# A gather ring of four hands of six chunks in place of three, in a graph layer with attention and experts

## The edit

`RING` has 24 slots of 1 KB a partition in place of 18. Fetch c goes to slot c mod 24, and waits for the product of chunk c - 24 in place of c - 18. There are four `gathered` semaphores, one for each held hand, counted in laps of the ring over the whole stage; before, they were counted in rounds. The rounds themselves, the order of the hands and of the attention between them, and all that VectorE does in the stage are as before. To make room, `W2H` and `W2L` and the second halves of `HFH` and `HFL` lie elsewhere in the expert stage, and VectorE waits for its own split of W1 before it scales W2.

```diff
     HAND = 6
     HANDS = 3
     RC = HANDS * HAND
+    HELD = 4
...
-        RING = sb("RING", [P, RC, C])
+        RING = sb("RING", [P, HELD * HAND, C])
...
-        W2H = sb("W2H", [P, NH, C], f32r)
-        W2L = sb("W2L", [P, NH, C], f32r)
...
         FW2 = sb("FW2", [P, NH, C])
-        HFH = sb("HFH", [P, 2, NH, BLK], f32r)
-        HFL = sb("HFL", [P, 2, NH, BLK], f32r)
+        HFH0 = sb("HFH0", [P, NH, BLK], f32r)
+        HFL0 = sb("HFL0", [P, NH, BLK], f32r)
+        W2H = sb("W2H", [P, NH, C], f32r)
+        W2L = sb("W2L", [P, NH, C], f32r)
+        HFH = [HFH0, sb("HFH1", [P, NH, BLK], f32r)]
+        HFL = [HFL0, sb("HFL1", [P, NH, BLK], f32r)]
...
-        gathered = [sem(f"gathered{h}") for h in range(HANDS)]
+        gathered = [sem(f"gathered{h}") for h in range(HELD)]
...
             def gather(c):
 
-                r, at = divmod(c, RC)
-                k = at % HAND
-                if r:
-                    pool.wait_ge(chunk_mm[k % 2], (c - RC) // 2 + 1)
+                lap, at = divmod(c, HELD * HAND)
+                if lap:
+                    pool.wait_ge(chunk_mm[c % 2], (c - HELD * HAND) // 2 + 1)
                 pool.indirect_dma_start(RING[:, at, :], None, xg_dram,
...
             def scale_w2():
                 dve.wait_ge(wb_done, 1)
+                dve.wait_ge(w1_split, 1 + TOPK)
...
             def hand(r, h, ks=range(HAND)):
+                lap, held = divmod(r * HANDS + h, HELD)
                 for k in ks:
                     s = k % 2
                     n = r * (RC // 2) + (h * (HAND // 2) + k // 2)
                     pe.wait_ge(sel_ready[s], n + 1)
                     pe.wait_ge(x_added[s], n)
                     if k == ks[0]:
-                        pe.wait_ge(gathered[h], r * (16 * HAND) + 16 * HAND)
-                    T.matmul(bank[6 + s][:, 0:C], SEL[:, k, :], RING[:, h * HAND + k, :], start=True, stop=True).then_inc(chunk_mm[s], 1)
+                        pe.wait_ge(gathered[held], (lap + 1) * 16 * HAND)
+                    T.matmul(bank[6 + s][:, 0:C], SEL[:, k, :], RING[:, held * HAND + k, :], start=True, stop=True).then_inc(chunk_mm[s], 1)
```

More of the change, by code:

```diff
@@ L796, in hidden @@
                         act.wait_ge(down_done[1], b - 1)
-                    for into in (HF[:, s, 0:width], HFH[:, par, n, 0:width]):
+                    for into in (HF[:, s, 0:width], HFH[par][:, n, 0:width]):
                         ins = act.activation(into, bank[s][:, 0:width], ACT.Gelu, bias=FB1[:, n // FJ, n % FJ:n % FJ + 1])
@@ L1290, in split_hidden @@
                     dve.wait_ge(gelu_done, b * NH + (n + 1))
-                    V.tensor_tensor(HFL[:, par, n, 0:width], HF[:, s, 0:width], HFH[:, par, n, 0:width].bitcast(f32),
+                    V.tensor_tensor(HFL[par][:, n, 0:width], HF[:, s, 0:width], HFH[par][:, n, 0:width].bitcast(f32),
                                     ALU.subtract).then_inc(hl_ready, 1)
@@ L1640, in down @@
                 rows = slice(u * P, (u + 1) * P)
-                products(bank[4 + u][:, 0:C], [(HFH[:, par, n, rows], HFL[:, par, n, rows], W2H[:, n, :], W2L[:, n, :])
+                products(bank[4 + u][:, 0:C], [(HFH[par][:, n, rows], HFL[par][:, n, rows], W2H[:, n, :], W2L[:, n, :])
                                                for n in range(NH)]).then_inc(down_done[u], 1)
```

## The computation

```python
def _L0_gnn_ref(X, edge_row, edge_col, edge_val, W, b):
    msgs = edge_val[:, None] * X[edge_col]
    h = jax.ops.segment_sum(msgs, edge_row, num_segments=N_NODES)
    return h @ W.T + b

xn = _layernorm(x, axis=-1)                        # x: 3125 x 256
x = x + _L0_gnn_ref(xn, src, dst, edge_weight, ...) + _L0_mix_ref(xn[None], ...)[0]
x = x + _L0_ffn_ref(_layernorm(x, axis=-1)[None], ...)[0]
return x
```

## Baseline

| | |
|---|---|
| median of 3 runs | 1122.39 us (1120.69 to 1122.65) |
| profiled execution | 1118.66 us, span 1116.9 us |
| busy: PE, DVE, POOL, ACT | 75%, 65%, 52%, 35% of the span |
| fetches into RING (L547, POOL) | x444, 424.6 us busy, mean 956 ns |
| idle of POOL just before them | 257.9 us |
| products with RING (L1456, PE) | x888, 306.4 us busy, from 252.7 to 930.3 us |
| additions to X (L1034, DVE) | x444, 188.6 us busy, idle before them 292.1 us |
| mean granted TensorE clock | 0.903 |

### Profiler output for the unedited kernel

The page is one execution under the profiler, slowest core; times in us unless marked ns, Lnnn a source line. Parts: engine busy times, 40 slices in busy tenths (PEclk is TensorE's granted clock), DMA queues, the critical chain, the costliest instruction groups (busy, mean ns, idle before and its releaser), DMA issues.

```text
span 1116.9 us, 15834 instructions
## 1 busy us (share of the span) xinstructions
PE 836.7 (75%) x4284; PEld 612.1 (55%) x4284; DVE 728.0 (65%) x1969; ACT 391.9 (35%) x979; POOL 578.1 (52%) x633
## 2 busy tenths in 40 slices
PE   0687699964766666666666877777777788899997
PEld 0463688852444433443443554445554554699997
DVE  7999888831544444444444566666766688777785
ACT  0450899922111111111111222222222235566652
POOL 2382444436666666666666566666666640053342
PEclk9889899986888888888888889988899898999999
DMA  7120000013333333333323233333333350100000
GB/s 225 38 80 0 1 0 0 0 25 91 88 104 90 104 90 105 89 104 88 106 86 108 75 106 93 108 91 90 91 89 90 82 61 1 48 20 25 25 25 26
DMA packets 39162, 77.28 MB, mean 69 GB/s; under 512 B 9860, under 2 KB 22585, under 8 KB 39097
## 3 DMA queue, kind: packets, MB, share of 16 engines
q0 software_dynamic: 21312, 58.22, 19.2%
q1 hardware_dynamic: 17784, 18.29, 5.2%
HBM read 70.00 MB, written 6.48 MB: 68 GB/s over the span
## 4 chain that ended last, share of the span: by engine, by line
PE 56%; DVE 17%; issue 11%; another core or an unknown queue 11%; DVEq 2%; DMA 1%; ACT 1%; POOL 1%; SPq 0%; POOLq 0%
PE bank L1456 19%; PE bank L1620 12%; PE bank L1423 9%; DVE X L1034 6%; PE bank L1474 4%; PE bank L1543 2%; PE bank L1480 2%; DVE SC L871 1%; PE bank L1546 1%; DMA X<-in_x 1%; PE bank L1533 1%; DVE SLOT L959 1%; PE bank L1429 1%; PE bank L1430 1%
## 5 line engine op out<-in xcount | busy, mean ns | idle before, releaser
L547 POOL DMA_INDIRECT RING<-xg_rows,SIX x444 | 424.6, 956 | 257.9 <-issue 112.7
L1456 PE MATMUL bank<-RING,SEL 128*128 128x256 f32 x888 | 306.4, 457 | 199.8 <-DVE X L1034 128.8
L1034 DVE TENSOR_TENSOR X<-bank,X 128x256 f32 x444 | 188.6, 425 | 292.1 <-remote 144.5
L1456 PEld LDWEIGHTS bank<-RING,SEL 128*128 128x128 f32 x888 | 159.4, 214 | 327.7 <-issue 319.8
L1026 DVE TENSOR_SCALAR SEL<-iota,SLO,SW 128x128 f32<-128x128 f32 x444 | 159.6, 361 | 0.0
L1423 PEld LDWEIGHTS bank<-OI,AS 128*128 128x128 f32 x832 | 97.0, 195 | 14.9 <-DVE AS L991 9.8
L1423 PE MATMUL bank<-OI,AS 128*128 128x128 f32 x832 | 97.2, 278 | 9.1 <-DVE AS L991 9.1
L535 POOL TENSOR_TENSOR AS<-LH,EPC 128x832 f32<-128x832 f32 x32 | 50.0, 1582 | 87.6 <-DVE LH L983 87.6
L627 ACT ACTIVATE LD<-iota,LANE 128x128 f32<-128x128 f32 x208 | 62.5, 387 | 41.6 <-DVE LANE L971 41.3
L664 ACT COPY XT<-bank 128x256 f32<-128x256 f32 x25 | 8.1, 375 | 187.5 <-remote 181.3
L798 ACT ACTIVATE HF<-bank,FB 128x256 f32<-128x256 f32 (+1 forms) x104 | 49.5, 476 | 37.6 <-PE bank L1620 33.8
(11 more groups left out here) (261 smaller groups left out, 1529.6 us busy)
## 6 DMA issues: line engine op xcount, KB each, us to landing
RING<-xg_rows,SIX POOLq DMA_INDIRECT x444
FW1A<-in_exp_w SPq DMA_DIRECT2D x8, 512.0 KB
X<-in_x SPq DMA_DIRECT2D x1, 3200.0 KB, 13.5
xg_rows<-XGS SPq DMA_DIRECT2D x12, 256.0 KB, 2.1
out<-YO SPq DMA_DIRECT2D x24, 128.0 KB, 1.7
FW<-in_exp_w SPq DMA_DIRECT2D x2, 512.0 KB, 4.5
QKVW<-in_qkv_wT SPq DMA_DIRECT2D x1, 768.0 KB
GW<-in_gnn_wT SPq DMA_DIRECT2D x1, 256.0 KB, 13.7
```

Source lines behind the costliest of these rows:

```text
L547: pool.indirect_dma_start(RING[:, at, :], None, xg_dram, bass.IndirectOffsetOnAxis(ap=SIX[:, c:c + 1], axis=0)).then_inc(gathered[at // HA ...
L1034: V.tensor_tensor(xt, bank[6 + s][:, 0:C], xt, ALU.add).then_inc(x_added[s], 1)
L1456: T.matmul(bank[6 + s][:, 0:C], SEL[:, k, :], RING[:, h * HAND + k, :], start=True, stop=True).then_inc(chunk_mm[s], 1)
```

## Forecast, written ahead of the run

The prediction took the consumer, not GpSimd's fetches, to set each turn, with the ring already full. Its terms summed to 0 us in each of 24 turns, so it forecast 1122.5 us, range 1085 to 1132.

## Timing with the edit

Change in run time: +0.85%.

The changed kernel takes 1134.08 us in the median of ten runs (1131.01 to 1137.35), against 1123.84 us before in the same comparison. The ratio is 1.0085, with a 95% interval of 1.0066 to 1.0104: slower by 0.9%, about 10 us. The profiled execution after takes 1133.32 us, with a span of 1131.6 us.

A forecast was written before the change was run, and what follows sets the result against it.

The forecast's parts named there:

- its sum: Over the whole gather stage: 0 us in each of 24 turns, since the change removes nothing from the path.
- what bounds a turn: Loop A: the ring is full when the pause ends, so the consumer sets the turn of some 27 us, not GpSimd's 22.5 us.
- the first six extra fetches, 6 x 1.25 = 7.5 us, run beside it: Gather stage: GpSimd gets six chunks further ahead; these fetches, 7.5 us, run beside the path and add nothing.
- for another reason: Pause of loop A: TensorE was late, but not for lack of landed rows; the pause has no named cause.
- the rival: First long pause: a run of fetches holds consumers back, 30 fetches lengthen it by 7.5 us, to about 1130 us; slower 0.28.
- chance of 0.30 for a faster kernel: Loop A's pause: a landing signal seen late, hidden by the deeper ring; up to 58 us, to about 1065 us; 0.30.
- The range's lower end: Whole kernel: 1085 us, the fastest time in the predicted range.

## Review

### Why the prediction was wrong

**The measured outcome and its main cause.** The kernel became 0.9% slower (ratio 1.0085, 1.0066 to 1.0104), mainly because a deeper ring lets GpSimd make six more fetches in an unbroken run, and late in such a run TensorE's signals to the other engines come late, most of them only when the run has landed. The first run grew from 24 to 30 fetches, and the stretch from round 0 to round 1 (a round is 18 chunks; rounds 0 to 11 are loop A, rounds 12 to 23 loop B) from 40.51 to 48.93 us. With all of the new memory kept and only the fetches held to the old lead of 18 chunks the kernel took 1125.89 us, ratio 1.0023 (0.9997 to 1.0050) to before, so about 8 of the 10 us are the deeper lead's. The loss is under 2%, so the outcome to which the prediction gave its largest chance, 0.42 for no clear change, is the one that came; but its sum had no loss in it, and the small size of the loss is no merit of that sum.

**Right: what bounds a turn.** The prediction said that the ring is full at the end of each pause of loop A, so that more slots can't shorten a turn. The turns of rounds 7 to 11 are 27.26 to 27.35 us after and 27.25 to 27.37 us before. In the timeline after, the pause still ends with GpSimd waiting for a slot:

```profile
415.08 0.42 DVE L1036 TENSOR_TENSOR X<-bank,X 128x256 f32 x1 [7.95 <-remote]
415.22 0.94 POOL L549 DMA_INDIRECT RING<-xg_rows,SIX  x1 [2.49 <-remote]
```

**Wrong: "the first six extra fetches, 6 x 1.25 = 7.5 us, run beside it".** This is the step that failed, and with it the sum of 0 us: the prediction put these fetches at nothing, and the stretch in which they fall grew by 8.4 us. The fetches don't run beside the consumers, they hold them up. The prediction took from the full ring that TensorE was late "for another reason", and then priced GpSimd's work as free. What stood in the trace against that was a coincidence in time: each pause of loop A after the first ends 2.1 to 2.3 us after the end of GpSimd's last fetch. With ten rounds' fetches left out the turn of loop A fell from 27.3 to 19.42 us. VectorE's wait in the pause gave 6.9 us of that (8.01 to 1.16 us), and the clock is part of the rest: TensorE was granted 1.00 of its full 2.4 GHz in a stretch of 50 us there and 0.86 in the same stretch before. There it drops to 0.50, its 1.2 GHz level, late in a pause in which no engine but GpSimd has a record, and is still there when work has begun again (stretches of the kernel before: busy us of PE, PEld, DVE, ACT and POOL, with instructions; granted clock, DMA share, GB/s):

```profile
402.00:403.50 1.50, 0.00 (x0) 0.00 (x0) 0.00 (x0) 0.00 (x0) 0.00 (x0) 0.50 0.29 87
405.00:406.50 1.50, 1.50 (x5) 0.74 (x4) 0.91 (x4) 0.00 (x0) 1.06 (x2) 0.50 0.31 87
```

So the fetches cost each turn twice, by the pause and by the clock after it.

**It is GpSimd's indirect fetches, not the traffic.** With loads of the same 128 KB put into the same slots by SyncE's queue behind the same waits the turn was 19.42 us as well, at 137 GB/s, and the kernel took 1043.99 us. That agrees with the Trainium skill, "SBUF — State Buffer", section "SBUF: two separate sides": DMA ports and engine ports are disjoint and don't slow each other. The same section says of the engines' ports to that memory that TensorE never waits there for another engine. TensorE's signals do come late here while GpSimd issues, by up to 7.7 us in a turn of loop A before the change, and no run shows whether a port has a part in it. SyncE's loads were plain ones of fixed rows, so whether it is the issuing by GpSimd or the indirect form that tells is not shown. The Trainium skill, "DMA: Bandwidth & Descriptors", section "SWDGE vs HWDGE vs iDMA", says that GpSimd writes the descriptors of its DMAs into rings in SBUF, and that DMAs from SyncE's and ScalarE's queues don't take this path. No run here shows those rings; that the loads from SyncE's queue cost nothing fits with them, and doesn't prove them the cause.

**The price of the rival was nearly right.** The prediction named as its strongest way to a slower kernel that a run of fetches itself holds the consumers back, and gave it 7.5 us, to about 1130 us. It measured 8.4 us from the first round to the second. The rest of the difference of the two profiled spans (14.7 us) is 2.0 us in the five turns after, 1.1 us in the expert stage, 3.5 us in loop B and 0.9 us ahead of the first fetch, less 1.2 us in the last round and the two hands after it; some 4 us of it are there because the profiled execution before was a quick one. The 1.1 us belong to the new places or the added wait: the stretch after the last addition was 186.7 us in the change, with the new memory and the old lead of 18, and with 12 slots, 188.4 us with the first run cut to 24 fetches, and 185.5 to 185.8 us in the kernel before and the three others that kept the old memory. The 3.5 us in loop B are not settled, and the deeper lead is not needed for them: from round 12 to round 23 it was 304.3 us in the change, and 303.3 to 304.6 us in the three other kernels with the new memory, with a lead of 12 or 18 chunks or the first run cut, against 300.8 us before and 299.5 and 302.7 us in two other kernels that had the old memory and loop B's old waits. That points at the new memory, by a difference hardly larger than the spread.

**The loss is one of lead, not of the first run alone.** With the first run alone cut to 24 fetches the kernel still took 1134.22 us (1.0098, 1.0061 to 1.0135): the six fetches joined the next run, and VectorE's wait there grew from 6.73 to 15.11 us. With 12 slots the first stretch was 8.3 us shorter than before, and yet the kernel took 1124.32 us (1.0026, 1.0000 to 1.0052); the largest loss against that was in the last round and the two hands after it, which took 42.2 us in place of 37.0 us, with 17 fetches still to issue at their start in place of 11. If a fetch held the consumers up by as much wherever it is made, more lead would only move that cost to the front and be paid back at the end. It is not: after the change, with 5 fetches left to issue there, this last stretch took 35.8 us, and with the new memory and the old lead of 18 it took 35.4 us, so that nothing of the 8.4 us is seen to come back. Why it does not is open.

**Rearranging the fetches isn't a remedy as tried.** With the last six fetches of a round held until the transposes were done, the pause at the transposes went and the kernel took 1169.92 us (1.0399): GpSimd idled 8.5 us in the turn looked at and then made runs of 16 to 18 fetches, late in which the additions stood 3.5 us apart in place of 0.6 to 0.8 us.

**Wrong in the other direction.** The chance of 0.30 for a faster kernel rested on the pause being a landing signal seen late, which a deeper ring would hide. What is late is not a landing: TensorE had passed its wait for the hand's rows at 395.07 us, 8.8 us before the pause at 403.85 us ended. The range's lower end came from this. Its upper end of 1132 us lay 2 us too low: the way to slower was priced at 7.5 us where 8.4 us were measured, and the new memory, with 1.0023 to before, at nothing.

**What stays open** is by which path GpSimd's issuing reaches TensorE, and whether TensorE's last steps or only its signals are held. The trace of the kernel before records updates of five of TensorE's semaphores between 403.78 and 403.95 us, about 0.04 us apart, for matmuls that it places between 395.8 and 397.4 us; that speaks for finished work with held signals, but matmul ends are modelled. Some signals come through in mid-run, late all the same: one of a matmul that ends at 395.64 us by the profile comes at 398.86 us, five microseconds ahead of the rest. How long a run must be before it tells is open too: late signals began 9 to 11 us into runs of loop A, and some 18 us into the very first. So is whether plain loads issued by GpSimd would do the same.

### What to carry to other kernels

That its buffers are full does not make an engine that only issues DMAs free of cost: look at whether the pauses of the others end with its runs, and test that by leaving the DMAs out for a few rounds before their depth is tuned. Where the addresses are known ahead, loads from SyncE's queue are the first thing to try: here they took 19.42 us a turn against 27.3 us. And a deeper prefetch can have a price at the start, here 8.4 us for six fetches of 1.25 us each, and there was little to win: before the change the profile shows TensorE waiting for rows once, 8.4 us ahead of the very first product.

### What the runs showed of the hardware

- Unbroken runs of indirect DMAs of GpSimd, one of 128 x 1 KB each 1.25 us, hold TensorE's signals back by up to 7.7 us in a turn of loop A before the change and by 13.3 us in the first pause of the stage (matmul's end at 263.81 us by the profile, its signal at 277.09 us), after the change by 21.6 us there (264.73 and 286.31 us); in the later pauses of loop A the last of them come 2.1 to 2.3 us after the end of a run's last fetch.
- Plain 128 KB loads from SyncE's queue, 137 GB/s over 50 us, left a turn of TensorE, VectorE and ScalarE at 19.42 us, as without any load.
- A matmul's record can stand 8 us ahead of the moment at which another engine sees its signal; the profile shows that as idle time ended by "remote" on the waiting engine, and as no wait of TensorE's own.
